# Stacked inverse transform products, a new layout of the spectrum in SBUF, and the upper half of the shifted sign rows written by a transfer

## What was changed

Four things are altered. In `over_w` two stacked products of 128 and 96 rows take the place of three of 65 rows: the lanes hold high and low parts together. In `over_h` each channel makes four products of 64 output rows instead of three of 65, two of them into lanes 0 to 63 and two into lanes 64 to 127. For that the spectrum is loaded as `z_raw` in four transfers per image, and GpSimd, idle before, spreads it into `zin` by three additions of zero per image. And `copy_rows` on VectorE copies only the lower 64 lanes of the signs; the upper 64 lanes go from `whole` to `split` by a transfer that the SP queue issues between the loads of x. In the stage that writes `zfreq` the order of columns and channels is exchanged, the edge column is scaled, and one transfer per image stores what two did.

```diff
 # the stage that writes zfreq
-            zf = sb("zf", [128, 2, 2, 33, C], F16)
+            zf = sb("zf", [128, 2, 2, C, 33], F16)
...
-                            for lanes, columns in Z_HALVES:
-                                sp.dma_start(zfreq[2 * j + i, lanes, :, 0:columns * C],
-                                             zf[lanes, i, :, 0:columns, :].rearrange("p l m c -> p l (m c)")).then_inc(stored[i], 16)
+                            sp.dma_start(zfreq[2 * j + i, :, :, :], zf[:, i, :, :, :].rearrange("p l c m -> p l (c m)")).then_inc(stored[i], 16)
...
 # the inverse stage: SP
-                    for lanes, columns in Z_HALVES:
-                        sp.dma_start(zin[lanes, i, :, at:at + columns, :]..., zfreq[...]).then_inc(z_in[i], 16)
+                    for part, of in enumerate((slice(0, 64), slice(64, 128))):
+                        for l in range(2):
+                            at = 64 * ((part + l) % 2)
+                            sp.dma_start(z_raw[at:at + 64, i, part, :, :].rearrange("p c m -> p (c m)"), zfreq[2 * j + i, of, l, :]).then_inc(z_in[i], 16)
+
+                def raise_rows(j, i, k):
+                    at = (k % RING) * CB
+                    fit = CB - 1 if at + CB == RING * CB else CB
+                    sp.wait_ge(signed, chunks_before(j, i, k) + 1)
+                    sp.dma_start(split[64:128, at + 1:at + 1 + fit, :].rearrange("p n w -> p (n w)"),
+                                 whole[64:128, at:at + fit, :].rearrange("p n w -> p (n w)")).then_inc(raised[k % RING], 16)
+                    if fit < CB and k + 1 < CHUNKS:
+                        sp.dma_start(split[64:128, 0, :], whole[64:128, at + fit, :]).then_inc(raised[k % RING], 16)
...
                 def step(at, there):
+                    if there(1):
+                        raise_rows(*at(1))
                     if there(0):
 ...
 # GpSimd
+                def spread(j, i, wait):
+                    pool.wait_ge(z_in[i], 64 * (j + 1))
+                    if wait:
+                        pool.wait_ge(dft_h, CHUNKS * (2 * j + i - 1))
+                    for part, to, of in ((slice(0, 2), 0, 0), (slice(0, 1), 32, 1), (slice(1, 2), 32, 0)):
+                        m = part.stop - part.start
+                        nc.gpsimd.tensor_tensor(zin[:, i, part, :, to:to + 32]..., z_raw[:, i, part, :, of:of + 32]...,
+                                                nothing[:, :].unsqueeze(1).to_broadcast((128, m * C, 32)), ALU.add).then_inc(z_spread, 1)
 # VectorE
                     nc.vector.tensor_copy(split[0:64, at:at + CB, 1:1 + W], whole[0:64, at:at + CB, 1:1 + W])
-                    ins = nc.vector.tensor_copy(split[64:128, at + 1:at + 1 + fit, 1:1 + W], whole[64:128, at:at + fit, 1:1 + W])
-                    if fit < CB and k + 1 < CHUNKS:
-                        ins = nc.vector.tensor_copy(split[64:128, 0, 1:1 + W], whole[64:128, at + fit, 1:1 + W])
-                    ins.then_inc(copied, 1)
 # TensorE
-                        for n, (s, l) in enumerate(SPLIT):
-                            ins = nc.tensor.matmul(h_ps[:, c, :], zin[:, i, s, :, k * OC + c], ih[:, l, :],
-                                                   start=n == 0, stop=n == 2)
+                        for lanes_of in ((slice(0, 128), slice(0, 128)), (slice(0, 64), slice(64, 128))):
+                            for part, lanes in enumerate(lanes_of):
+                                first = lanes.stop - lanes.start == 128
+                                ins = nc.tensor.matmul(h_ps[64 * part:64 * part + 64, c, :], zin[lanes, i, part, k * OC + c, :],
+                                                       ih[lanes, part if first else 2, :], start=first, stop=not first)
...
-                            for n, (s, l) in enumerate(SPLIT):
-                                ins = nc.tensor.matmul(w_ps[q % 2][:, c, :], zrow[:, i, s, h0:h0 + 4, :]..., iw[0:V, l, :],
-                                                       start=n == 0, stop=n == 2)
+                            rows_of = (128, 96)
+                            for l in range(2):
+                                ins = nc.tensor.matmul(w_ps[q % 2][:, c, :], zrow[0:rows_of[l], i, l, h0:h0 + 4, :]..., iw[0:rows_of[l], l, :],
+                                                       start=l == 0, stop=l == 1)
...
                     if q == 0:
+                        turns = 2 * (2 * j + i) + k // RING + 1
+                        pe.wait_ge(raised[k % RING], ...)
                         pe.wait_ge(copied, chunks_before(j, i, k) + 1)
```

More of the change, by code:

```diff
@@ L54 @@
 RING = 4
-Z_HALVES = ((slice(0, 64), 33), (slice(64, 128), 32))
+ROOT2 = (1393, 985)
 def halves(x):
@@ L93, in constants @@
     x = np.round(np.concatenate([np.cos(th) + np.sin(th), np.cos(th) - np.sin(th)]), 15)
-    ih = np.stack(halves(x), 1)
+    hi, lo = halves(x)
+    ih = np.stack([np.tile(hi[:64], (2, 1)), np.tile(hi[64:], (2, 1)), lo], 1)
     vc = [32 - d for d in range(32)] + [0]
@@ L97, in constants @@
     w = np.arange(W)[None]
-    x = np.concatenate([np.cos(ang(F0 + np.array(vc)[:, None], w)), np.sin(ang(F0 + np.array(vs)[:, None], w))])
+    (cos_hi, cos_lo), (sin_hi, sin_lo) = (halves(np.round(f(ang(F0 + np.array(of)[:, None], w)), 15)) for f, of in ((np.cos, vc), (np.sin, vs)))
+    assert not cos_lo[0].any()
     iw = np.zeros((128, 2, W), np.float16)
-    iw[:V, 0], iw[:V, 1] = halves(np.round(x, 15))
+    iw[0:32] = cos_hi[0:32, None]
+    iw[32:63, 0] = cos_lo[1:32]
+    even = np.arange(W) % 2 == 0
+    iw[63] = np.sign(np.round(np.cos(ang(F0, np.arange(W))), 15)) * np.where(even, ROOT2[0], ROOT2[1]) / 1024
+    iw[64:96] = sin_hi[:, None]
+    iw[96:128, 0] = sin_lo
     c = p % 32
@@ L707, in mix_stage @@
             PICKS_ACT = 4
-            z_hi, z_lo = sem("z_hi"), sem("z_lo")
+            z_hi, z_lo, spare_set = sem("z_hi"), sem("z_lo"), sem("spare_set")
             stored = [sem(f"z_stored{i}") for i in range(2)]
@@ L713, in parts @@
                 lower, upper = slice(0, 64), slice(64, 128)
-                return ((lambda l: zf[:, i, l, 0:32, :].rearrange("p (q e) c -> p e q c", q=4), v_ps[i][:, 0:8, :, :]),
-                        (lambda l: zf[lower, i, l, 32, :], v_ps[i][lower, 8, 0, :]),
-                        (lambda l: zf[upper, i, l, 0, :], v_ps[i][upper, 8, 0, :]))
+                return ((lambda l: zf[:, i, l, :, 0:32].rearrange("p c (q e) -> p c q e", q=4), v_ps[i][:, 0:8, :, :].rearrange("p e q c -> p c q e"), 1.0),
+                        (lambda l: zf[lower, i, l, :, 32], v_ps[i][lower, 8, 0, :], 1024 / ROOT2[0]),
+                        (lambda l: zf[upper, i, l, :, 0], v_ps[i][upper, 8, 0, :], 1.0))
             def all_images(eng, pick, image):
@@ L742, in _ @@
                             sp.wait_ge(z_lo, 3 * (2 * j + i) + 3)
-                            for lanes, columns in Z_HALVES:
-                                sp.dma_start(zfreq[2 * j + i, lanes, :, 0:columns * C],
-                                             zf[lanes, i, :, 0:columns, :].rearrange("p l m c -> p l (m c)")).then_inc(stored[i], 16)
+                            sp.dma_start(zfreq[2 * j + i, :, :, :], zf[:, i, :, :, :].rearrange("p l c m -> p l (c m)")).then_inc(stored[i], 16)
                     for i in range(2):
-                        sp.wait_ge(stored[i], 32 * (NB // 2))
+                        sp.wait_ge(stored[i], 16 * (NB // 2))
                 @block.tensor
@@ L792, in image @@
                         b = 2 * j + i
-                        for n, (out, cells) in enumerate(parts(i)):
+                        for n, (out, cells, scale) in enumerate(parts(i)):
                             dve.wait_ge(z_hi, 3 * b + 3)
@@ L796, in image @@
                                 dve.wait_ge(z_lo, 3 * b + 2)
-                            nc.vector.tensor_tensor(out(1), cells, out(0), ALU.subtract).then_inc(z_lo, 1)
+                            if scale == 1.0:
+                                nc.vector.tensor_tensor(out(1), cells, out(0), ALU.subtract).then_inc(z_lo, 1)
+                            else:
+                                nc.vector.scalar_tensor_tensor(out=out(1), in0=cells, scalar=scale, in1=out(0), op0=ALU.mult, op1=ALU.subtract).then_inc(z_lo, 1)
+                    for i in range(2):
+                        ins = nc.vector.memset(zf[64:128, i, :, :, 32], 0.0)
+                    ins.then_inc(spare_set, 1)
+                    dve.wait_ge(spare_set, 1)
                     all_images(dve, pick, image)
@@ L813, in image @@
                         if not first:
-                            act.wait_ge(stored[i], 32 * j)
-                        for n, (out, cells) in enumerate(parts(i)):
+                            act.wait_ge(stored[i], 16 * j)
+                        for n, (out, cells, scale) in enumerate(parts(i)):
                             if n == 2:
                                 act.wait_ge(z_hi, 3 * b + 2)
```

(71 more changed lines are left out.)

## The program it belongs to

```python
def spectral(x, weight, bias):
    X = dht2d(x)                                  # fft2, real minus imaginary part
    Xr = flip_periodic(X)
    Xc, Xrc = X[:, :, sl_h, sl_w], Xr[:, :, sl_h, sl_w]      # 64 x 64 modes
    x_even, x_odd = (Xc + Xrc) * 0.5, (Xc - Xrc) * 0.5
    total = einsum('bixy,ioxy->boxy', x_even, weight) \
          + einsum('bixy,ioxy->boxy', x_odd, flip_periodic(weight))
    return dht2d(pad(total), is_inverse=True) + bias

def binary_conv(x, weight, gamma, beta, running_mean, running_var):
    out = conv3x3(sign(x), sign(sign(weight) + 0.01))        # padded by one
    inv = gamma / sqrt(running_var + 1e-5)
    return relu(out * inv + (beta - running_mean * inv))

x = x + spectral(group_norm(x), ...)
x = x + binary_conv(group_norm(x), ...)
```

## Baseline

| | |
|---|---|
| median of 3 runs | 2304.33 us |
| the profiled execution | 2293.89 us, span 2292.1 us |
| mean granted TensorE clock | 0.845 |
| TensorE, VectorE, ScalarE, GpSimd busy | 1577.6, 1856.6, 1379.5, 554.8 us |
| DMA, mean over the span | 227 GB/s |

### Profiler output for the unedited kernel

One profiled execution on the slowest core, in us unless ns is written; L12 is line 12 of the kernel. 1 busy time (PEld: TensorE's weight loads), 2 busy tenths in 40 slices (PEclk: granted clock), 3 DMA queues, 4 the chain that ended last, 5 costly groups with the idle time before them and its releaser, 6 DMA issues. The chain is left out here.

```text
span 2292.1 us, 63040 instructions
## 1 busy us (share of the span) xinstructions
PE 1577.6 (69%) x25398; PEld 1192.3 (52%) x25398; DVE 1856.6 (81%) x3150; ACT 1379.5 (60%) x1315; POOL 554.8 (24%) x263
## 2 busy tenths in 40 slices
PE   0046565656656663345539999898998989989997
PEld 0045565555556663344536555555655555655553
DVE  7699999999999961114638898899998989889998
ACT  1477777777877850016815666566665656656665
POOL 0077777777878750000000000000000000000000
PEclk9987777777778785556669999999999999999999
DMA  7955555655556557872467999999898999989999
GB/s 313 364 205 202 197 195 194 207 193 195 196 190 210 195 209 217 292 243 59 102 120 164 254 261 257 248 254 268 247 262 239 264 249 267 245 241 261 253 269 262
DMA packets 411428, 519.28 MB, mean 227 GB/s; under 512 B 30992, under 2 KB 327184, under 8 KB 408080
## 3 DMA queue, kind: packets, MB, share of 16 engines
q1 hardware_dynamic: 266768, 371.88, 54.0%
q10 hardware_dynamic: 144384, 143.31, 22.6%
HBM read 346.27 MB, written 168.83 MB: 225 GB/s over the span
## 5 line engine op out<-in xcount | busy, mean ns | idle before, releaser
L1072 ACT ACTIVATE act_out<-c_ps,bn_shift,inv 128x1024 f32<-128x1024 f32 x256 | 307.9, 1204 | 357.1 <-PE c_ps L1148 250.7
L1122 PE MATMUL w_ps<-iw,zrow 65*128 65x256 f16 x3072 | 401.7, 283 | 100.8 <-DVE zrow L965 58.9
L422 POOL TENSOR_TENSOR g_lo<-x_or_w,g_hi 128x3584 f16<-128x3584 f32 x64 | 448.6, 7010 | 18.4 <-DVE g_hi L352 15.1
L1148 PE MATMUL c_ps<-whole,taps 128*32 128x512 bf16 x3120 | 411.7, 394 | 3.6 <-ACT act_out L1072 3.3
L1148 PE MATMUL c_ps<-split,taps 128*32 128x512 bf16 (+2 forms) x3168 | 411.7, 387 | 0.0
L1009 DVE SCALAR_TENSOR_TENSOR y<-w_ps,out_scale,y 128x512 f32<-128x512 f32 x512 | 360.1, 741 | 58.6 <-PE w_ps L1122 58.6
L1122 PEld LDWEIGHTS w_ps<-iw,zrow 65*128 65x128 f16 x3072 | 290.4, 101 | 219.5 <-DVE y L1009 97.2
L443 ACT ACTIVATE x_or_w<-x_or_w,shift,rstd 128x1024 f32<-128x1024 f32 x256 | 296.8, 1230 | 140.0 <-POOL shift L416 140.0
L1016 DVE SCALAR_TENSOR_TENSOR y<-act_out,cols,y 128x1024 f32<-128x1024 f32 x256 | 327.0, 1279 | 6.7 <-ACT act_out L1072 2.6
L323 DVE BATCH_NORM_STATS2 st<-x_or_w 128x6 f32<-128x512 f32 x512 | 309.5, 678 | 12.5 <-DMA x_or_w<-x 12.5
L521 PE MATMUL y_ps<-bh,g_hi 128*128 128x68 f16 x4096 | 246.6, 209 | 17.7 <-issue 14.1
(11 more groups left out here) (80 smaller groups left out, 1848.3 us busy)
## 6 DMA issues: line engine op xcount, KB each, us to landing
x_or_w<-x SPq DMA_DIRECT2D x64, 2048.0 KB, 9.3
y<-x SPq DMA_DIRECT2D x512, 256.0 KB, 5.8
out<-y ACTq DMA_DIRECT2D x512, 256.0 KB, 5.2
x_or_w<-w_pairs SPq DMA_DIRECT2D x64, 512.0 KB, 7.3
s<-spec SPq DMA_DIRECT2D x64, 260.0 KB, 4.4
wt<-w SPq DMA_DIRECT2D x8, 2048.0 KB, 22.8
w_pairs<-w_piece SPq DMA_DIRECT2D x16, 1024.0 KB, 4.1
spec<-so ACTq DMA_DIRECT2D x64, 138.1 KB, 4.0
```

Source lines behind the costliest of these rows:

```text
L422: nc.gpsimd.tensor_tensor(g_lo[:, k % 2, LO_DVE:UC, :], xin[:, k, LO_DVE:UC, :], g_hi[:, k % 2, LO_DVE:UC, :], ALU.subtract).then_inc(lo_p ...
L1072: nc.scalar.activation(act_out[:, q, :, :], c_ps[q][:, :, :], ACT.Relu, bias=shift[:, :], scale=inv[:, :]).then_inc(relu_done, 1)
L1122: ins = nc.tensor.matmul(w_ps[q % 2][:, c, :], zrow[:, i, s, h0:h0 + 4, :].rearrange("v h c -> v (h c)"), iw[0:V, l, :], start=n == 0, sto ...
L1148: ins = nc.tensor.matmul(c_ps[q][32 * r:32 * r + 32, to:to + m, :], taps[lanes, r, kx, :], tile[lanes, b:b + m, kx:kx + W], start=kx == 0, ...
```

## Forecast, written ahead of the run

The prediction took TensorE, VectorE and the DMA engines to be near their limit together in the inverse stage. From 2304 us it took 42 for faster chunks and added 4 for spreading: about 2266 us, 8 times in 10 between 2215 and 2335.

## On the chip

The edit hardly moved the run time (-0.47%).

The changed kernel takes 2292.46 us (median of 20 runs, 2283.23 to 2297.55) against 2301.32 us before (20 runs, 2297.37 to 2310.89). The ratio is 0.9953, with a 95% interval of 0.9941 to 0.9965: 0.5% faster, or about 9 to 11 us, where 38 us were forecast. The profiled execution has a span of 2289.2 us.

The account below looks back on a forecast made before the run.

Parts of the forecast that it names:

- the direction: Whole kernel: faster than before; faster by over 0.5% was given a chance of 0.62.
- the term of 0.3 to 0.35 us a chunk: Inverse stage: a chunk falls from 8.5 to 8.2 us, over 128 chunks about 42 us saved.
- 6.9 us of VectorE's work a chunk: Inverse stage: VectorE's work of about 7.6 us a chunk less the 0.7 us copy, at most 90 us in all.
- 1.05 us a chunk: Inverse stage, TensorE: a third of the 3.15 us per chunk spent on the product over the width goes.
- 4 us at the start of the stage: Start of the inverse stage: GpSimd's spreading stands ahead of the first product and costs some 4 us.
- a ceiling near 290 GB/s: Inverse stage, DMA engines: at 290 GB/s a chunk's 2.41 MB, 12% more bytes, take 8.3 us.
- The prediction's rival: Inverse stage: no DMA room beyond 253 GB/s, 9.0 us a chunk, about 2370 us; slower by over 0.5% had chance 0.22.

## Review

### Why the prediction was wrong in its size

The forecast was 2266 us, 38 us less than before; the direction was right, and 9 to 11 us came. The main cause, stated outright: the 0.70 us of copying taken from VectorE per chunk brought a steady chunk (the second, sixth or seventh of an image) only from 7.60 to 7.55 us, because a loop of dependences across three engines takes 7.55 us. What was gained came at the borders of images, about 25 us, and 12.5 us of it were paid back ahead of the first chunk.

The step that failed is the term of 0.3 to 0.35 us a chunk, 42 us in all: relief of VectorE and TensorE, held back only by the DMA engines at 290 GB/s. In its place the average chunk went from 8.32 to 8.15 us, 0.17 us or 21.8 us in all, and the DMA engines weren't what held it back. That the direction came out right was in part luck, as the prediction didn't speak of the borders.

**VectorE's copy.** The prediction put 0.3 to 0.35 us a chunk for the copy and the smaller products together, on the reasoning that VectorE, TensorE and DMA are each near their limit. It looked at busy shares and not at the loop through them: `add_x` (VectorE), the last products over the width, half a convolution and the product over the height (TensorE), the high part of zrow (ScalarE), its low part, called zrow low here, and `add_x` again (VectorE). This loop lay at 7.48 us in the old kernel, just hidden by VectorE's 7.60 us: with the transfer alone, in the old kernel, the time was 2302.07 us, no gain, and a steady chunk took 7.48 us. With zrow low moved behind the first two `add_x` in the changed kernel, a change of order and nothing else, steady chunks took 6.76 us, VectorE had no gap again, and the whole took 2248.53 us. So the prediction's 6.9 us of VectorE's work a chunk were about right; they weren't the limit while the loop stood. The 44 us of that run aren't the price of the loop alone: in the old kernel the same order left steady chunks at 7.60 us and still gave 36 us, at the borders and in the third and fourth chunks.

**TensorE's products.** The prediction took off 1.05 us a chunk, a third of the time of the products over the width. Measured are 0.62 us in chunks at full clock: 12 products took 1.31 us and 8 take 1.00, twice a chunk. And it left out that the product over the height grew from 12 products in 1.57 us to 16 in 1.85, which lies in the loop; the two halves of the output didn't run side by side, for 16 products in 1.85 us are 116 ns each, against 131 ns of the 12 before. Net 0.34 us, a third of what was counted. Leaving out 8 of the 16 products over the height brought the changed kernel to 2233.82 us, 59 us less, 12.8 of them ahead of the first chunk.

**GpSimd.** The prediction gave its spreading 4 us at the start of the stage and nothing after. Without the spreading of later images the changed kernel took 2284.51 us, 5 to 8 us less, hardly clear of noise. With VectorE copying both halves, it makes the difference between 2350.52 and 2280.85 us. Of the four combinations the picture is: spreading left out, the transfer inside SBUF is worth nothing (2284.51 with it, 2280.85 without); spreading in, it is worth 58 us (2292.46 against 2350.52), as a VectorE that waits for the loop has slack for most of GpSimd's hold-up. With both copies on VectorE an addition that takes 1.28 us lasted 4.66 us beside GpSimd's first addition. The Trainium skill, "SBUF — State Buffer", section "Who interferes with whom", says that a VectorE instruction with two SBUF inputs contends with a GpSimd instruction that reads SBUF, and that one in a two-port mode contends with GpSimd, which shares a pair of ports with it: whoever issues first keeps the pair for its whole instruction, and the other fully blocks. The traces agree: it is additions with two SBUF inputs and the copies that are stretched (to 4.8 and 2.9 us at most with both copies on VectorE; in the changed kernel the copy alone, to 3.07), while zrow low, with one input from PSUM, stayed at 1.21 to 1.22 us.

**The DMA engines.** The prediction held the chunk at 8.2 us because it saw a ceiling near 290 GB/s. The changed kernel runs at 292 GB/s, and at 298 to 302 with zrow low moved, so the ceiling was put too low and isn't what holds the changed kernel. It may not be far away: one more transfer of 0.23 MB a chunk cost 52 us, at 300 to 311 GB/s, though the queue that issues the other transfers also waited for it, and which of the two cost the time wasn't tested. The prediction's rival, DMA engines with no room beyond 253 GB/s and 9.0 us a chunk, didn't come.

**Where the gain came from after all.** From the borders of images, where the chunks of one image give way to those of the next, and which the prediction didn't speak of. Of the 15 borders TensorE waits 5.6 to 7.0 us for zrow at five, where the loop over pairs of images starts its next turn, and there goes on at half its clock; at the others it waits 2.4 to 2.6 us. That is so before and after. The chain of waits of the kernel before behind one of the five (start us, us, what):

```profile
1464.56 0.84 ACT zrow L1058
1465.42 1.23 DVE zrow L965
1466.79 2.74 PE w_ps L1122 x12
1469.53 2.68 PE c_ps L1148 x23
1472.21 2.03 PE w_ps L1122 x12
1474.24 1.41 PE c_ps L1148 x24
1475.65 1.57 PE h_ps L1109 x12
```

and of the kernel after:

```profile
1475.98 0.84 ACT zrow L1096
1476.85 1.23 DVE zrow L1008
1478.21 1.89 PE w_ps L1161 x8
1480.10 2.11 PE c_ps L1189 x22
1482.21 1.00 PE w_ps L1161 x8
1483.21 1.41 PE c_ps L1189 x24
1484.62 1.85 PE h_ps L1147 x16
```

The granted clock behind these waits is 0.50, the lower level of 1.2 GHz. In the kernel before it still was 0.50 from 1467 to 1471 us and 0.70 from 1471 to 1475; in the kernel after 0.50 from 1478.2 to 1480, 0.63 to 1482, and 1.00, the upper level of 2.4 GHz, from there. With fewer products at the lower level TensorE needs 8.26 us from the first product to the end of the product over the height, where it needed 10.43. Between two zrow lows the chunk behind this border went from 12.96 to 10.78 us, and at a border with the short wait from 11.41 to 10.66.

Over all 15 borders, from the first `add_x` of an image's last chunk to that of the next image's second, the kernel before needs 316.1 us and the one after 291.4, 24.7 less. This is the stacked products' doing: with the transfer alone the borders take 316.6 us, with the stacked products and no transfer and no spreading of later images 292.4. What the other chunks gave and what GpSimd took cancelled roughly in the 21.8 us that the whole stretch of products over the width gained. Against that stands work ahead of it: the stage that writes `zfreq` became 5.4 us longer, and the way to the first product over the width 7.1 us, where 4 us were forecast for the start of the stage and nothing for the other. With these costs and with neither spreading of later images nor the transfer, the stacked products are worth 18 us.

### What to carry to other kernels

When an engine shows no gap, follow the chain of one steady round across all engines before counting its relief as time: here the next loop lay 0.05 us below. An idle GpSimd isn't free beside a full VectorE that copies and adds in SBUF; price its work by a run with it left out. Look at the rounds that aren't steady too: here they held the gain. And test a change's parts alone and crossed, since a part that is worth nothing by itself (the transfer inside SBUF) was worth 58 us beside another (the spreading by GpSimd).

### What the runs showed of the hardware that was not expected

VectorE's addition held up by GpSimd took 4.66 us for 1.28, beside a GpSimd addition of 3.7 to 5.2 us, and the 14 later spreadings cost 61 us in the stage with a full VectorE (both copies on VectorE), 4.4 us each, though one image's three additions take 10 to 11 us.

Products into two halves of 64 output rows, one after the other, gave 116 ns each, against 131 ns of the products before that filled one range of lanes, so no overlap shows; the convolution's into four quarters of 32 gave 24 in 1.41 us, 59 ns each with twice the columns. The weight loads of the former stand end to end (16 in 1.71 us); whether they are the limit wasn't tested.

The DMA engines moved 298 to 302 GB/s over stretches of 200 us with zrow low moved, and 311 with one more transfer of 0.23 MB a chunk, where the trace before had 253: a busy share of 0.94 didn't mean that no room was left, as the share rose to 1.09.
